# Leaf rotations by a scan on VectorE without GpSimd, and half of two passes of the paired root search handed to ScalarE

### What is the reference?

```
deg = jnp.sum(A, axis=-1)
d_isqrt = jax.lax.rsqrt(deg)
Lap = deg[..., :, None] * jnp.eye(n, dtype=A.dtype) - A
Lap_norm = d_isqrt[..., :, None] * Lap * d_isqrt[..., None, :]
_, U = jnp.linalg.eigh(Lap_norm)
agg = jnp.einsum('bmn,bmd->bnd', U, features)
...
ret = jnp.einsum('bnm,bmo->bno', U, out)
```

### What does the change do?

It has two parts, and some moves that make room for them.

**Leaves.** `p_rotate` goes. The 15 rotations of a leaf, applied one after the other along the columns, are a first-order recurrence along each row of the matrix. So each row is laid out along the free dimension in reverse (`v_a` and `v_b`, four blocks of 1024 floats carved out of the unused upper half of `vt`), and VectorE applies a whole set with one `tensor_tensor_scan` and four elementwise instructions (`rotate`). The scan needs the factors spread over the 16 rows of a leaf; ScalarE writes that copy (`a_expand`) between its front work and its second square root of the sweep. A set is applied one sweep later, between the first slot and the root's wait, and two more times after the sweeps. One copy then brings the result into `l_z`, whose layout is now row-contiguous for SP, so that the leaf store is one transfer in place of four. GpSimd clears the lower half of `vt` early as before, the upper half after the leaves.

**Paired search.** In paired iterations ScalarE forms pole minus guess of half 1, with one activation for each problem (16 or 32, the negated guess as bias) into `row_tiles[:, 1]`, while VectorE works on half 0. ScalarE also sums the slope of half 0 (`accum_out`) from `row_tiles[:, 2]`, while VectorE works on half 1. VectorE negates the guesses (`eta_neg`) at the start of an iteration and waits for the sums at its end. As the two row tiles are in use during the search, SP now waits for `solved` before it fetches the four deflation rows of the next pair, not only before the pole rows.

```diff
-        l_z = lane(LEAF, LQ, LEAF)
+        l_z = lane(LQ, LEAF, LEAF)
-        l_cs = lane(LEAF, LQ, 3)
+        l_cs = lane(3, LQ, LEAF)
+        v_a, v_b, v_u, v_s = (vt[:, 32 + 8 * n:40 + 8 * n, :].rearrange("p a b -> p (a b)") for n in range(4))
...
+            def rotate(src, dst, expanded):
+                lp(v.tensor_tensor(rows_of(v_u), rows_of(src), each_row(1), ALU.mult))
+                v.wait_ge(S("rotated"), expanded)
+                lp(v.tensor_tensor_scan(dst, v_s, v_u, 0.0, ALU.mult, ALU.add))
+                lp.go(v.tensor_tensor(rows_of(v_u), rows_of(src), each_row(2), ALU.mult))
+                lp.after(lp.n)
+                lp(v.tensor_tensor(rows_of(src)[:, :, :, dn], rows_of(dst)[:, :, :, dn], each_row(1)[:, :, :, up], ALU.mult))
+                lp(v.tensor_tensor(rows_of(dst)[:, :, :, dn], rows_of(src)[:, :, :, dn], rows_of(v_u)[:, :, :, up], ALU.add))
...
-                    v.wait_ge(S("rotated"), rotated)
                     lp.go(v.tensor_tensor(by_leaf(1), tmp[:, 0], off, ALU.add))
...
                 v_front_slot(v, lp, group, u, "first")
+                rotate((v_a, v_b)[u % 2], (v_b, v_a)[u % 2], group * STAGES + (u + 1))
                 v.wait_ge(root_ready, root_done(1))
...
+            rotate(v_a, v_b, SWEEPS + 1)
             v.wait_ge(root_ready, SWEEPS * 2 + N - 1)
             for i in reversed(range(LEAF - 1)):
-                rotation(run2(1), i, SWEEPS + 1)
+                rotation(run2(1), i)
                 lp.after(lp.n)
+            rotate(v_b, v_a, SWEEPS + 2)
+            lp(v.tensor_copy(l_z[:, :, ::-1, :], rows_of(v_a).rearrange("p q r k -> p q k r")))
             lp.rewind()
-            v.wait_ge(S("rotated"), SWEEPS + 2)
             v.sem_inc(leaves_ready, 1)
-        def p_rotate(p, lp):
...
                 with v.Fori(0, ROOT_ITERS) as it:
                     lp.rewind()
+                    nth = i * ROOT_ITERS + it + (PAIRED[lev] * ROOT_ITERS - ROOT_ITERS + 1)
+                    if halves == 2:
+                        v.tensor_scalar(mine(eta_neg, 1), mine(eta, 1), -1.0, None, ALU.mult).then_inc(S("guess_ready"), 1)
+                        sums(0)
+                        v.wait_ge(S("slope_summed"), nth)
+                        v.tensor_tensor(slope, mt, mr, ALU.mult).then_inc(S("slope_ready"), 1)
+                        v.wait_ge(S("slope_ready"), nth)
+                        v.wait_ge(S("apart_ready"), nth)
+                        invert(apart)
+                        lp(v.tensor_tensor(mt, wx[1], mr, ALU.mult))
+                        lp.go(v.tensor_reduce(mine(fe, 1), mt, X, ALU.add))
+                    else:
+                        sums(0)
+                    lp(v.tensor_tensor(mr, mt, mr, ALU.mult))
+                    lp.go(v.tensor_reduce(mine(dfe, halves - 1), mr, X, ALU.add))
+                    if halves == 2:
+                        v.wait_ge(S("slope_summed"), nth + 1)
...
+        def a_expand(a, nth):
+            a.wait_ge(S("rotations_ready"), nth)
+            a.copy(v_s.rearrange("p (q r k) -> p q r k", q=LQ, r=LEAF), over(l_cs[:, 0], LEAF, 2)).then_inc(S("rotated"), 1)
...
+                                a.wait_ge(S("guess_ready"), nth)
+                                for g in range(GS[lev]):
+                                    at = GS[lev] + g
+                                    ins = a.activation(tile_g(row_tiles[:, 1, :], g), tile_g(second_tiles[:, 0, :], g), ACT.Identity,
+                                                       bias=ms[:, 27, at:at + 1])
+                                ins.then_inc(S("apart_ready"), 1)
+                                a.wait_ge(S("slope_ready"), nth)
+                                for g in range(GS[lev]):
+                                    src = tile_g(row_tiles[:, 2, :], g)
+                                    ins = a.activation(src, src, ACT.Copy, accum_out=ms[:, 10, g:g + 1])
+                                ins.then_inc(S("slope_summed"), 1)
...
-            p.memset(vt[:, :, :], 0.0).then_inc(vt_cleared, 1)
+            p.memset(vt[:, 0:32, :], 0.0).then_inc(vt_cleared, 1)
+            p.wait_ge(leaves_ready, 1)
+            p.memset(vt[:, 32:, :], 0.0).then_inc(vt_cleared, 1)
-            p_rotate(p, pool_lp)
...
-            for q in range(LQ):
-                sy.dma_start(leaf_of[:, q], l_z[:, :, q, :]).then_inc(leaves_stored, 16)
+            sy.dma_start(leaf_v_dram.rearrange("g (h q) c r -> (g h) (q c r)", h=2),
+                         l_z.rearrange("p q c r -> p (q c r)")).then_inc(leaves_stored, 16)
...
                     sy.wait_ge(S("deflate_spread"), i * PAIR[lev] + (SOLVES[lev] + 1))
+                    sy.wait_ge(S("solved"), i + (PAIRED[lev] + 1))
                     rows_from(row_tiles[:, 0:4], slice(0, 4), 0, "scan_rows_in")
-                    sy.wait_ge(S("solved"), i + (PAIRED[lev] + 1))
                     rows_from(row_tiles[:, 4:7], slice(4, 7), 0, "pole_rows_in")
```

More of the change, by code:

```diff
@@ L473, in v_leaves @@
                             (l_keep[:, :], 1.0), (sq[:, 0], 1.0), (sq[:, 1], 0.0), (root_of[:, 0], 1.0), (root_of[:, 1], 0.0),
[L474 removed]
+                            (sq_two, 1.0), (root_two, 1.0), (t16(0), 0.0), (v_s, 0.0), (l_cs[:, 0], 0.0), (l_cs[:, 1], 1.0), (l_cs[:, 2], 0.0), (l_t[:, 4:8], 0.0), (ct, 0.0), (same, 0.0)):
                 n_set = st.go(v.memset(tile, x))
@@ L477, in v_leaves, with rotation @@
             st(v.memset(l_keep[:, 0::LEAF], 0.0))
-            by_leaf = lambda k: l_cs[:, :, :, k].rearrange("p i q -> p q i")
+            by_leaf = lambda k: l_cs[:, k, :, ::-1]
+            rows_of = lambda ap: ap.rearrange("p (q r k) -> p q r k", q=LQ, r=LEAF)
+            each_row = lambda k: over(l_cs[:, k], LEAF, 2)
+            v.sem_inc(S("rotated"), 1)
+            def rotate(src, dst, expanded):
[6 more added lines that the diff above has]
+                lp(v.tensor_tensor(rows_of(dst)[:, :, :, dn], rows_of(src)[:, :, :, dn], rows_of(v_u)[:, :, :, up], ALU.add))
             v_front_start(v, st)
-            def rotation(run, i, rotated):
+            def rotation(run, i):
                 tmp, mask, off = l_t[:, 2:4], l_t[:, 4:6], t16(6)
@@ L644, in sweep @@
                     n_g = lp.go(v.tensor_tensor(pair(GAM, i), over(num, 2, 2), pair(R_INV, j), ALU.mult))
-                    rotation(run2(1 - u % 2), i, group * STAGES + (u + 1))
+                    rotation(run2(1 - u % 2), i)
                     lp.after(n_g)
@@ L677, in v_leaves @@
                     sweep(group, u)
+            rotate(v_a, v_b, SWEEPS + 1)
             v.wait_ge(root_ready, SWEEPS * 2 + N - 1)
             for i in reversed(range(LEAF - 1)):
-                rotation(run2(1), i, SWEEPS + 1)
+                rotation(run2(1), i)
                 lp.after(lp.n)
+            rotate(v_b, v_a, SWEEPS + 2)
+            lp(v.tensor_copy(l_z[:, :, ::-1, :], rows_of(v_a).rearrange("p q r k -> p q k r")))
             lp.rewind()
-            v.wait_ge(S("rotated"), SWEEPS + 2)
             v.sem_inc(leaves_ready, 1)
-        def p_rotate(p, lp):
-            p.sem_inc(S("rotated"), 1)
-            with p.Fori(0, SWEEPS + 1) as sw:
-                p.wait_ge(S("rotations_ready"), sw + 1)
-                for i in reversed(range(LEAF - 1)):
-                    at = i % 4
-                    if at == 3 or i == LEAF - 2:
-                        n = at + 1
-                        of_rows = lambda t: t[:, i - at:i + 1].rearrange("p i q k -> p (i q) k")
-                        lp(p.tensor_tensor(l_zc[:, 0:n].rearrange("p i q c r -> p (i q) c r"), over(of_rows(l_z), 2, 2),
-                                           over(of_rows(l_cs)[:, :, 1:3], LEAF, 3), ALU.mult))
-                    f = l_fc[:, i % 2]
-                    by_side = over(l_cs[:, i, :, 0:2].rearrange("p q c -> p c q"), LEAF, 3)
-                    lp(p.tensor_tensor(f, over(l_z[:, i + 1], 2, 1), by_side, ALU.mult))
-                    lp(p.tensor_tensor(l_z[:, i:i + 2], f, l_zc[:, at].rearrange("p q c r -> p c q r"), ALU.add))
-                lp.rewind()
-                p.sem_inc(S("rotated"), 1)
         WIDE = GB * N
@@ L982, in v_level_merge @@
             (gap, last, wsum, wn, right, org, wc, sgm, eta, fe, dfe, y0, dy, cc, aa, qq, num, den, t0, t1, on,
-             own_w, own_d, offv, le, wd, qx) = (q(i) for i in range(27))
+             own_w, own_d, offv, le, wd, qx, eta_neg) = (q(i) for i in range(28))
+            apart, slope = cmp_(row_tiles[:, 1, :]), cmp_(row_tiles[:, 2, :])
             diag_c, super_c = pl[f"diag{blk}"][:, 0:blk], pl[f"super{blk}"][:, 0:blk]
@@ L1073, in v_level_merge @@
                     lp.rewind()
-                    for h in both:
-                        sums(h)
-                        lp(v.tensor_tensor(mr, mt, mr, ALU.mult))
-                        n_s = lp.go(v.tensor_reduce(mine(dfe, h), mr, X, ALU.add))
-                        if h < halves - 1:
-                            lp.after(n_s)
```

(10 more changed lines are left out.)

29 lines of the change are left out of this document (14 added, 15 removed).

### What does the profiler show before the change?

How to read it: one execution, slowest core, us unless ns; L and a number is a source line. 1 busy time by engine, 2 the same in 40 slices (tenths; PEclk the granted TensorE clock), 3 DMA queues, 4 the chain that set the end, 5 groups by cost and what they waited for, 6 DMA issues and landing times.

```text
span 6778.1 us, 60058 instructions
## 1 busy us (share of the span) xinstructions
PE 2516.6 (37%) x16082; PEld 1645.2 (24%) x16082; DVE 5267.2 (78%) x19535; ACT 1080.2 (16%) x3167; POOL 1128.3 (17%) x1482
## 2 busy tenths in 40 slices
PE   1444444443292726447251171000682000100476
PEld 0121222222141414233141161000571000100354
DVE  5666666666899999999669887999798999999300
ACT  0000000001223222231220030000230000000255
POOL 0000000000344444444412031000420000100000
PEclk9666666655586767758575585555795555555688
DMA  4000000000000000000120004000002000100110
GB/s 112 14 16 25 14 16 16 18 20 25 18 13 7 13 7 10 3 7 0 19 52 0 0 7 94 0 0 0 7 13 95 25 0 19 43 0 0 37 50 13
DMA packets 150157, 140.40 MB, mean 21 GB/s; under 512 B 36685, under 2 KB 136666, under 8 KB 142938
## 3 DMA queue, kind: packets, MB, share of 16 engines
q1 hardware_dynamic: 149850, 136.97, 7.4%
HBM read 110.43 MB, written 26.41 MB: 20 GB/s over the span
## 4 chain that ended last, share of the span: by engine, by line
DVE 70%; PE 17%; DMA 5%; issue 3%; ACT 3%; SPq 1%; POOL 1%; DVEq 0%; ACTq 0%; POOLq 0%; PEldq 0%
PE psum L1818 7%; DVE big_b L1033 3%; DVE big_a L1041 2%; DVE big_a L1043 2%; DVE ms L1044 2%; DVE ms L1077 2%; DVE big_b L1076 2%; DVE big_b L634 2%; DVE gvec L364 2%; DVE big_b L647 2%; DVE big_b L1037 2%; DVE big_b L1031 1%; PE psum L1838 1%; DVE big_b L637 1%; DMA big_b<-rows_dram 1%
## 5 line engine op out<-in xcount | busy, mean ns | idle before, releaser
L1818 PE MATMUL psum<-big_a 128*32 128x508 f32 (+59 forms) x4032 | 444.6, 612 | 39.6 <-ACT big_a L1781 39.6
L1961 PE MATMUL psum<-plane,big_b 128*128 128x128 f32 x192 | 36.8, 371 | 934.3 <-DVEq L1157 917.9
L1276 DVE RECIPROCAL f_ln<-f_ln 128x16 f32<-128x16 f32 x20 | 5.1, 253 | 432.4 <-ACT f_ln L1385 430.9
L1951 PE MATMUL psum<-big_b 128*128 128x128 f32 x384 | 70.5, 369 | 652.2 <-ACT big_b L1899 652.2
L1641 POOL TENSOR_TENSOR big_a<-big_a,plane 128x2048 f32<-128x2048 f32 x28 | 183.5, 6554 | 759.8 <-ACT big_a L1605 625.9
L1471 PE MATMUL psum<-plane,big_a 128*128 128x128 f32 x192 | 50.1, 429 | 674.3 <-ACT big_a L1392 652.7
L1868 ACT ACTIVATE ms<-ms 128x64 f32<-128x64 f32 (+1 forms) x36 | 8.7, 243 | 1800.6 <-DVE ms L1097 1648.8
L701 POOL TENSOR_TENSOR big_b<-big_b 128x128 f32<-128x128 f32 x615 | 286.0, 465 | 48.3
L696 POOL TENSOR_TENSOR big_b<-big_b 128x512 f32<-128x512 f32 (+1 forms) x164 | 168.3, 1026 | 739.9 <-DVEq L526 730.3
L1982 POOL MEMSET big_b<- 128x2304 f32 x1 | 2.0, 2022 | 1646.8 <-DVEq L415 1646.8
L700 POOL TENSOR_TENSOR big_b<-big_b 128x128 f32<-128x128 f32 x615 | 260.3, 423 | 48.2
(11 more groups left out here) (669 smaller groups left out, 10604.4 us busy)
## 6 DMA issues: line engine op xcount, KB each, us to landing
big_a<-rows_dram SPq DMA_DIRECT2D x4, 4096.0 KB, 12.2
vt<-pairs_dram SPq DMA_DIRECT2D x504, 32.0 KB
big_a<-rows_dram SPq DMA_DIRECT2D x4, 2048.0 KB, 17.0
big_a<-rows_dram SPq DMA_DIRECT2D x2, 3072.0 KB, 15.0
big_b<-rows_dram SPq DMA_DIRECT2D x2, 3072.0 KB, 22.0
big_b<-adj SPq DMA_DIRECT2D x2, 2048.0 KB, 17.5
big_b<-adjT SPq DMA_DIRECT2D x2, 2048.0 KB, 39.2
lap_dram<-big_b SPq DMA_DIRECT2D x4, 1024.0 KB, 11.2
```

The source lines that it names most:

```text
L1818: ins = t.matmul(psum[i * SPAN:i * SPAN + MW, 0, 0:4 * wide], v_masked[:, i, q * MW:(q + 1) * MW], anode[:, g:g + 4, k + 1:N + 2 * u], sta ...
L1951: ins = t.matmul(bank(4, g), deflate[:, g, :], w_full[:, g, :], start=True, stop=True)
```

### How fast was the old version?

| | |
|---|---|
| median of 3 runs | 6777.59 us (6776.52 to 6789.82) |
| the profiled execution | 6779.89 us |
| its span, first to last instruction | 6778.1 us |
| VectorE busy | 5267.2 us, 78% |
| TensorE, ScalarE, GpSimd busy | 2516.6, 1080.2, 1128.3 us |
| share of VectorE in the chain that ended last | 70% |

### What did the forecast say?

VectorE was taken to bound the leaf sweeps and merge levels, its busy time in the leaves partly waiting on GpSimd. Leaves -61, search -108 and SP's wait +10 give -159 us, so 6619 us, range 6570 to 6685.

### Faster or slower?

The edit saved 2.5% of the run time.

The changed kernel takes 6608.1 us (median), the one before 6779.5: a ratio of 0.9747, 95% interval 0.973 to 0.9764, so 160 to 183 us less. The prediction was 6619 us, with 6570 to 6685 as its range: 160 us less, where the medians differ by 171. The profiled execution of the changed kernel took 6620.5 us, span 6618.7, and is the longest of its four, 12.4 over their median; the trace is compared with the trace before by spans, 6778.1 to 6618.7, a difference of 159.4 us.

A forecast was written before the change was run, and what follows sets the result against it.

The forecast's parts named there:

- The hold: Leaf sweeps: VectorE, held beside GpSimd's rotations, gets back 3.3 us in a head and 5.3 at a sweep's end.
- the end of the sweep with no clean sample: From chain step i = 3 to the next sweep: 5.3 us given back, bounds 4.5 to 5.9; 212 us over forty sweeps.
- The rotation: Leaf sweeps: VectorE's five added instructions cost 7.2 us a sweep, bounds 7.0 to 7.9; 288 us over forty sweeps.
- Rival 4: Leaf rotations: each wide instruction at 1.3 times the price, 2.2 us in 42 rotations, giving 6710 us; chance 0.07.
- ScalarE's copy, costed at nothing: Leaf sweeps: the 1024-column copy before ScalarE's second root, needed some 13 us after it is asked for, costs nothing.
- The front: Leaf sweeps: shorter sweeps meet TensorE's front work, costing 2 us in one batch, perhaps 4 over all four.
- a rival of +26: Leaf sweeps 6 to 8 of each batch: VectorE waits 5 to 8 us each time for the front, 6645 us; chance 0.12.
- The search: 24 paired iterations: each 4.5 us shorter as ScalarE takes over a subtraction and a sum, 108 us in all.
- ScalarE's price at level 64: Paired search: 32 activations of 64 columns at the 128-column price, 12.5 us for differences and 9.4 for sums.
- rival 2: Paired search: ScalarE's hand-over is on the path, half of the 108 us goes, giving 6673 us; chance 0.10.
- Behind the sweeps: After the last sweep: 21.3 us of new work in place of GpSimd's 30.0, saving 8.7 us.
- SP's order: Start of the last pair: later scan rows and pole rows cost 10 us, once; bounds 8 and 14.

The follow-up runs named there:

- no_gpsimd: The kernel before with GpSimd's rotation arithmetic left out, only its semaphores kept, VectorE's program unchanged: 0.9605 of before, 268 us less.
- search_alone: The kernel before with only the search part and SP's order changed, GpSimd still rotating: 0.9857 of before, 97 us less.
- two_rows_early: The changed kernel with ScalarE's scratch moved to the last two scan rows, so the first two load before `solved` again: 0.9737 of before.
- both_sums: `two_rows_early` with half 0's first sum also made by ScalarE: 0.9665 of before, 49 us less than `two_rows_early`.
- leaves_alone: The changed kernel with its search part and SP's order undone, only leaf rotations on VectorE: 0.9908 of before, 62 us less.
- poles_by_half: `both_sums` with half 1's pole rows awaited only at half 1, and at level 128 half 1's first sum on ScalarE: 0.9608 of before, 6509 us.
- apart_tripled: The changed kernel with ScalarE's pole differences made three times in each paired iteration: 0.9828 of before, 55 us over the changed kernel.

### Why was the prediction right?

**The hold.** 8.6 us a sweep were predicted; `no_gpsimd` gives back 8.9 in sweep 24, and over all 40 sweeps the two traces of before and after give 342 us, 8.6 each. The step that carried most doubt, the end of the sweep with no clean sample, had 5.3 between bounds of 4.5 and 5.9; it is 5.37 (11.53 to 6.16). Counting held instructions one by one was nearer than carrying the head's share over, and the two experiments with idle GpSimd work show why: the share depends on what GpSimd does.

**The rotation.** 7.2 predicted, 7.40 measured. The five durations add up to the 7.05 that were taken from rows, and three of the gaps are the 0.035 of the prediction; the two at waits that stand alone (ahead of the scan and of L631) are 0.12. Over 40 sweeps that is 8 us (296 for 288), of which 5 came back: the ends of the sweeps gave 214 where 212 were forecast, and the heads, with the front's waits, 127 where 129 - 4 were. Rival 4, 1.3 times the price, is excluded. ScalarE's copy, costed at nothing, was done 5.1 us or more before the scan in each sweep of the profiled run.

**The front.** Predicted +4, with 0.12 for a rival of +26. In the changed kernel's waits one single sweep waits for the convolution:

```profile
DVE big_a L1299 <- PE psum L1533: 2.7, 1, 2.7
```

So of the 4 us forecast 2.7 came, and in one batch of the four. The rival had its mechanism right, only the sweeps did not get short enough: `no_gpsimd`, 7.4 a sweep shorter still, waits 102 us.

**The search.** Predicted 4.5 an iteration, measured 4.65; the waits added cost nothing that shows. ScalarE's price at level 64 was the wrongest number of the text: 12.5 and 9.4 us from rows of 128 columns, called an upper bound; it is 7.75 for the differences and 7.6 for the sums (32 of 0.24). So the cover is 10.9 us wide (18.6 - 7.75), not 6.5, and rival 2 deserved less than 0.10. (The parts that the prediction names for half 0 add up to 21.5, not to its 19; the trace has 18.6: a subtraction, an inversion of 9.35 and three passes.) By the element ScalarE is slower, 4.77 against 2.29 us for the same differences at level 128, and that decides nothing here: `search_alone` is 97 us faster, because ScalarE's time is not on the path. The rule of the Trainium skill ("ScalarE: Activation LUTs", section "Rules for kernel authors") that additions belong on VectorE thus holds here for the single operation and not for the kernel.

**Behind the sweeps.** -8.7 predicted, -8.3 in the trace. The prediction counted from the start of the last sweep's last instruction (3258.20) and not from its end (3258.42), and the parts that it names for the new work add up to 21.1, not 21.3; the trace has 21.4.

**SP's order.** +10 predicted, +8.7 in the trace. The idle time ahead of deflation grew by 13.0 us where I had 12, and 2.9 of it came back at the pole rows, 1.4 in the instructions beside GpSimd, which were held for less.

**What was not in the sum.** The stretches outside the change moved by -1.3 us in all, but not by nothing each. The +3.6 ahead of the first sweep, forecast at +1 for the clearing, cannot be told from chance: `before`, `search_alone` and `no_gpsimd` have the same program there and start their first sweep at 1752.6, 1754.1 and 1759.1. Another is plain: the last products of level 64. Windows over that stretch, of the changed kernel and then of the one before (columns as in the windows above, the granted clock behind the last count):

```profile
4688.00:4711.00 23.00, 16.27 (x80) 15.52 (x80) 2.29 (x1) 6.20 (x4) 0.00 (x0) 0.63 0.00 0
```

```profile
4787.00:4803.00 16.00, 9.62 (x80) 9.04 (x80) 2.29 (x1) 5.83 (x4) 0.00 (x0) 1.00 0.00 1
```

The same 80 matmuls take 16.3 us at a granted clock of 0.63 and 9.6 at 1.00, and VectorE waits for them: 20.04 us where it was 13.39, 6.6 more. 1.00 is the upper of the clock's two levels, 2.4 GHz; in the changed kernel it was at or near the lower one, 1.2 GHz, from 4684 to 4695 (0.53) and from 4698 to 4708 (0.50). What TensorE had done just before was alike in both, a burst of 32 matmuls, a pause of 2.05 us and one of 16. Why the clock differs stays open. It does not follow the change: the same wait is 13.4 in `search_alone`, `two_rows_early` and `both_sums`, 16.6 to 16.9 in `leaves_alone`, `poles_by_half` and `no_gpsimd`, whose levels are those of the kernel before, and 20.1 in `apart_tripled`. So half of the 12.4 us by which the profiled run of the changed kernel exceeds its median may stand here; no trace of its other three runs was kept.

### What carries over to other kernels?

A busy engine may be held, not working: look for one instruction that is several times as long as its like, and see whether another engine's instruction ends with it. Taking the second engine's work away then gives back the hold, and the price of doing the work on the first can be read from rows of the same width. What is given back has to be counted instruction by instruction where it stands: the held share ran from 0.5 to 0.8 of GpSimd's time, less with many short instructions, more with few long ones. An engine that is slower by the element is still the right place for a sum when its result is asked for later than it is ready; price it from rows of its own width, and check what stands behind the same queue.
